# Queries and keys projected from two float32r parts of y and of the weights, with the parts made by GpSimd

### Which function is being tuned?

```python
h = concat([cls, patches @ conv_w + conv_b], 1) + pos_embed   # 64 images, 197 tokens, 128 channels
for i in range(4):
    y = layernorm(h, ln1_w[i], ln1_b[i])
    q, k, v = split(y @ qkv_w[i] + qkv_b[i])                  # 8 heads of 16
    attn = softmax(q @ k.T * 16 ** -0.5)
    h = h + (attn @ v) @ proj_w[i] + proj_b[i]
    y = layernorm(h, ln2_w[i], ln2_b[i])
    h = h + gelu(y @ fc1_w[i] + fc1_b[i]) @ fc2_w[i] + fc2_b[i]
h = layernorm(h, norm_w, norm_b)
h = h + attention_without_weights(layernorm(h))
h = h + experts(layernorm(h))                                 # 8 experts, 1024 tokens each
```

### What does the change do?

q and k are now each computed as three accumulating float32r matmuls, high weight by high y, high weight by low y and low weight by high y. POOL makes the high and low part of the transposed y of each pair; DVE makes those of the weights once a layer. v still takes float32 operands, and is projected first, before the parts are needed: the order through bank 5 is y transposed, v, q, k. In a slot v's projection stands where q's stood (after group 3), q's where k's stood (after group 5), and k's where v's stood (after group 7). ScalarE takes v out after group 4's exponential, q after group 6's, and k after group 0's in the next slot. Centred y no longer has a buffer of its own (`xc`): it is written to `y` and scaled in place, so centring waits for the transposes of the pair before.

```diff
-            wqkv = sb("wqkv", [128, 3 * D])
+            wv = sb("wv", [128, D])
-            xc = sb("xc", [R, 4, D])
+            y_hi = sb("y_hi", [128, W2], f32r)
+            y_lo = sb("y_lo", [128, W2], f32r)
+            w_hi = sb("wqk_hi", [128, 2 * D], f32r)
+            w_lo = sb("wqk_lo", [128, 2 * D], f32r)
...
# POOL
                 def centre(n, j):
+                    wait(pool, yT_ps, n)
...
-                    pool.tensor_tensor(xc[:, :, :], h[:, bass.ds(j * 4, 4), :], mv[:, :, 0:1].to_broadcast([R, 4, D]), ALU.subtract).then_inc(ln_centred, 1)
+                    pool.tensor_tensor(y[:, :, :], h[:, bass.ds(j * 4, 4), :], mv[:, :, 0:1].to_broadcast([R, 4, D]), ALU.subtract).then_inc(ln_centred, 1)
...
+                def y_in_parts(n):
+
+                    wait(pool, qk_ps, n * 2)
+                    pool.wait_ge(yT_ready, n + 1)
+                    pool.sem_inc(passed, 1)
+                    pool.tensor_copy(y_hi[:, :], yT[:, :]).then_inc(y_hi_ready, 1)
+                    pool.wait_ge(y_hi_ready, n + 1)
+                    pool.tensor_tensor(y_lo[:, :], yT[:, :], y_hi[:, :].bitcast(f32), ALU.subtract).then_inc(y_parts, 1)
...
+                        if "kload" in on and "tail" in on:
+                            parts(n + 2, 1, k_loaded)
                         if "norm" in on:
-                            norm(n + 4, k + 4)
+                            deviation(n + 4)
+                            centre(n + 4, k + 4)
                         if "project" in on:
-                            both_parts(n + 3)
+                            y_in_parts(n + 3)
+                        if "norm" in on:
+                            scale(n + 4, k + 4)
+                        if "project" in on:
+                            parts(n + 3, 0, q_loaded)
...
# ACT, in a slot
                         exps(n, 0, on)
+                        if "kload" in on and "tail" in on:
+                            projected(n + 2, 1)
...
                         exps(n, 3, on)
+                        exps(n, 4, on)
                         if "project" in on:
-                            projected(n + 3, 0)
-                        exps(n, 4, on)
+                            values(n + 3, b3)
...
                         exps(n, 6, on)
                         if "project" in on:
-                            projected(n + 3, 1)
+                            projected(n + 3, 0)
                         exps(n, 7, on)
-                        if "project" in on:
-                            values(n + 3, b3)
...
# PE
-                    pe.matmul(ps[:, 5, 0:W2], wqkv[:, i * D:(i + 1) * D], yT[:, :], start=True, stop=True).then_inc(qk_ps, 1)
+                    cut = slice(i * D, (i + 1) * D)
+                    pe.matmul(ps[:, 5, 0:W2], w_hi[:, cut], y_hi[:, :], start=True, stop=False)
+                    pe.matmul(ps[:, 5, 0:W2], w_hi[:, cut], y_lo[:, :], start=False, stop=False)
+                    pe.matmul(ps[:, 5, 0:W2], w_lo[:, cut], y_hi[:, :], start=False, stop=True).then_inc(qk_ps, 1)
...
                         group(3)
                         if "project" in on:
-                            project(n + 3, 0)
+                            project_v(n + 3)
...
                         group(5)
                         if "project" in on:
-                            project(n + 3, 1)
+                            project(n + 3, 0)
...
                         group(7)
                         if "project" in on:
-                            project_v(n + 3)
+                            project(n + 3, 1)
```

More of the change, by code:

```diff
@@ L296, in build @@
             yT_ps, yT_ready = sem("yT_ps"), sem("yT_ready")
+            y_hi_ready, y_parts, w_hi_ready = sem("y_hi_ready"), sem("y_parts"), sem("wqk_hi_ready")
             qk_ps, x_ready, hi_ready, parts_ready = (sem(n) for n in ("qk_ps", "x_ready", "hi_ready", "parts_ready"))
@@ L462, in centre @@
                 def centre(n, j):
+                    wait(pool, yT_ps, n)
                     pool.wait_ge(ln_rstd, n + 1)
                     pool.sem_inc(passed, 1)
-                    pool.tensor_tensor(xc[:, :, :], h[:, bass.ds(j * 4, 4), :], mv[:, :, 0:1].to_broadcast([R, 4, D]), ALU.subtract).then_inc(ln_centred, 1)
+                    pool.tensor_tensor(y[:, :, :], h[:, bass.ds(j * 4, 4), :], mv[:, :, 0:1].to_broadcast([R, 4, D]), ALU.subtract).then_inc(ln_centred, 1)
                 def scale(n, j):
                     hp = h[:, bass.ds(j * 4, 4), :]
-                    wait(pool, yT_ps, n)
                     pool.wait_ge(ln_centred, n + 1)
-                    pool.tensor_tensor(y[:, :, :], xc[:, :, :], rstd[:, :].rearrange("p (t a) -> p t a", a=1).to_broadcast([R, 4, D]), ALU.mult).then_inc(y_ready, 1)
+                    pool.tensor_tensor(y[:, :, :], y[:, :, :], rstd[:, :].rearrange("p (t a) -> p t a", a=1).to_broadcast([R, 4, D]), ALU.mult).then_inc(y_ready, 1)
                     pool.tensor_tensor(hp, hp, bproj[:, :].rearrange("p (a d) -> p a d", a=1).to_broadcast([R, 4, D]), ALU.add).then_inc(hbias, 1)
@@ L524, in layer @@
                                 centre(n1 + NORMS[p], NORMS[p])
+                            if p - 1 in TURNS:
+                                y_in_parts(n1 + TURNS[p - 1])
                             if p - 1 in NORMS:
                                 scale(n1 + NORMS[p - 1], NORMS[p - 1])
-                            if p - 2 in TURNS:
-                                both_parts(n1 + TURNS[p - 2])
+                            if p - 3 in TURNS:
+                                both_parts(n1 + TURNS[p - 3])
                 pool.wait_ge(weights_ready, 1)
@@ L534, in _ @@
                         both_parts(j - 1)
+                    y_in_parts(j)
                 norm(3, 3)
@@ L552, in normed @@
                     wait(act, v_ps, n)
+                    wait(act, y_parts, n)
                     act.activation(yT[:, :], ps[:, 5, 0:W2], ACT.Copy).then_inc(yT_ready, 1)
@@ L671, in layer @@
                             transposed(p + 2)
-                        if more and p - 1 in TURNS:
-                            projected(n1 + TURNS[p - 1], 0)
+                        if more and p - 2 in TURNS:
+                            projected(n1 + TURNS[p - 2], 0)
                         if p + 1 < PAIRS:
@@ L677, in layer @@
                             normed(n1 + TURNS[p])
-                        if more and p - 2 in TURNS:
-                            values(n1 + TURNS[p - 2], TURNS[p - 2])
+                        if more and p - 1 in TURNS:
+                            values(n1 + TURNS[p - 1], TURNS[p - 1])
                         if p + 4 < PAIRS:
                             normed2(p + 4)
-                        if more and p - 1 in TURNS:
-                            projected(n1 + TURNS[p - 1], 1)
+                        if more and p - 2 in TURNS:
+                            projected(n1 + TURNS[p - 2], 1)
                         if more and p == 29:
@@ L691, in _ @@
                     normed(j)
+                    values(j, j)
                     projected(j, 0)
                     projected(j, 1)
-                    values(j, j)
                 maxima(0, 0)
@@ L750, in turn_y @@
                     pe.wait_ge(y_ready, n + 1)
-                    wait(pe, v_ready, n)
+                    wait(pe, x_ready, n * 2)
                     for t in range(4):
@@ L757, in project @@
                     if i == 0:
-                        pe.wait_ge(yT_ready, n + 1)
+                        pe.wait_ge(y_parts, n + 1)
+                        pe.wait_ge(v_ready, n + 1)
                     else:
                         pe.wait_ge(x_ready, n * 2 + 1)
-                    pe.matmul(ps[:, 5, 0:W2], wqkv[:, i * D:(i + 1) * D], yT[:, :], start=True, stop=True).then_inc(qk_ps, 1)
+                    cut = slice(i * D, (i + 1) * D)
+                    pe.matmul(ps[:, 5, 0:W2], w_hi[:, cut], y_hi[:, :], start=True, stop=False)
+                    pe.matmul(ps[:, 5, 0:W2], w_hi[:, cut], y_lo[:, :], start=False, stop=False)
+                    pe.matmul(ps[:, 5, 0:W2], w_lo[:, cut], y_hi[:, :], start=False, stop=True).then_inc(qk_ps, 1)
                 def project_v(n):
-                    pe.wait_ge(x_ready, n * 2 + 2)
+                    pe.wait_ge(yT_ready, n + 1)
                     for t in range(4):
-                        last = pe.matmul(ps[0:R, 5, t * D:(t + 1) * D], yT[:, t * R:(t + 1) * R], wqkv[:, 2 * D:3 * D], start=True, stop=True)
+                        last = pe.matmul(ps[0:R, 5, t * D:(t + 1) * D], yT[:, t * R:(t + 1) * R], wv[:, :], start=True, stop=True)
                     last.then_inc(v_ps, 1)
@@ L874, in transposes @@
                         if p == 0:
-                            pe.wait_ge(v_ready, n0 + PAIRS)
+                            pe.wait_ge(x_ready, (n0 + PAIRS) * 2)
                         else:
@@ L878, in transposes @@
                         if p == 28 and more:
```

(18 more changed lines are left out.)

### What does the profiler show before the change?

How to read it: one execution, slowest core, us unless ns; L and a number is a source line. 1 busy time by engine, 2 the same in 40 slices (tenths; PEclk the granted TensorE clock), 3 DMA queues, 4 the chain that set the end, 5 groups by cost and what they waited for, 6 DMA issues and landing times. The chain is left out here.

```text
span 3175.5 us, 86868 instructions
## 1 busy us (share of the span) xinstructions
PE 2838.8 (89%) x27710; PEld 2091.0 (66%) x27710; DVE 2232.8 (70%) x6033; ACT 1998.1 (63%) x3650; POOL 1530.4 (48%) x1770
## 2 busy tenths in 40 slices
PE   8779999999999999999999999999999977883683
PEld 8746666668666666776666668766666766782462
DVE  7747777768577776877777758777777668886410
ACT  6437777756577776657777756677776658880230
POOL 0245555426355552455555515455553237782586
PEclk9859999989899999999999979999999899995796
DMA  9433333302233332023333311333332001223243
GB/s 339 163 70 86 85 85 85 87 9 40 59 88 82 89 83 65 5 49 86 85 85 85 87 32 17 69 88 85 86 85 72 2 3 32 55 63 41 49 70 32
DMA packets 210774, 228.47 MB, mean 72 GB/s; under 512 B 53928, under 2 KB 196094, under 8 KB 210558
## 3 DMA queue, kind: packets, MB, share of 16 engines
q1 hardware_dynamic: 198968, 216.92, 27.9%
q0 software_dynamic: 11264, 8.66, 2.1%
q10 hardware_dynamic: 326, 0.15, 0.0%
HBM read 50.70 MB, written 17.51 MB: 21 GB/s over the span
## 5 line engine op out<-in xcount | busy, mean ns | idle before, releaser
L1035 DVE TENSOR_REDUCE negmax<-ps 99x4 f32<-99x792 f32 x1024 | 1005.5, 982 | 262.7 <-PE ps L738 257.1
L579 ACT ACTIVATE probs<-ps 99x792 f32<-99x792 f32 x1024 | 847.9, 828 | 338.0 <-PE ps L725 309.6
L725 PE MATMUL ps<-Q,K 49*99 49x198 f32 x4096 | 451.6, 300 | 64.8 <-ACT probs L579 60.2
L782 PE MATMUL ps<-probs,V 99*32 99x198 f32 (+1 forms) x8192 | 472.3, 350 | 0.0
L725 PEld LDWEIGHTS ps<-Q,K 49*99 49x99 f32 x4096 | 265.2, 166 | 231.3 <-ACT probs L579 106.0
L738 PE MATMUL ps<-K,Q 48*99 48x198 f32 x4096 | 377.8, 263 | 10.9 <-DVE negmax L1035 7.8
L478 POOL CAST hi<-xqk 128x396 fp32r<-128x396 f32 x256 | 132.9, 519 | 510.6 <-ACT xqk L558 501.1
L738 PEld LDWEIGHTS ps<-K,Q 48*99 48x99 f32 x4096 | 272.0, 167 | 25.6 <-DVE negmax L1035 14.7
L782 PEld LDWEIGHTS ps<-probs,V 99*32 99x32 f32 (+1 forms) x8192 | 220.8, 112 | 101.4 <-issue 5.1
L480 POOL TENSOR_TENSOR lo<-xqk,hi 128x396 fp32r<-128x396 f32 x256 | 268.0, 1047 | 20.5
L906 PEld LDWEIGHTS ps<-wfc,hid 128*99 128x99 f32 x2048 | 237.4, 167 | 33.5 <-issue 17.7
(11 more groups left out here) (243 smaller groups left out, 5514.8 us busy)
## 6 DMA issues: line engine op xcount, KB each, us to landing
Q<-hi SPq DMA_DIRECT2D x512, 99.0 KB, 3.3
K<-hi SPq DMA_DIRECT2D x512, 99.0 KB, 3.5
xt<-in_x SPq DMA_DIRECT2D x16, 2352.0 KB, 9.8
Q<-lo SPq DMA_DIRECT2D x256, 99.0 KB, 3.5
K<-lo SPq DMA_DIRECT2D x256, 99.0 KB, 3.5
out_dram<-h SPq DMA_DIRECT2D x64, 98.0 KB
table<-r_g SPq DMA_DIRECT2D x64, 98.0 KB
Q<-mT SPq DMA_DIRECT2D x256, 6.2 KB
```

The source lines that it names most:

```text
L579: act.activation(probs[:, 2 * g:2 * g + 2, :], ps[0:R, 0:2, 0:2 * W], ACT.Exp, scale=SCALE).then_inc(probs_ready, 1)
L725: last = pe.matmul(ps[0:R, o, t * W:(t + 1) * W], K[rows, b, c, im * W + t * R:im * W + (t + 1) * R], Q[rows, b, c, im * W:(im + 1) * W], ...
L782: last = pe.matmul(ps[32 * i:32 * i + 32, 4, c * W:(c + 1) * W], V[0:rows_k, b, im * 2 + tk, hd, :], probs[0:rows_k, im * HEADS + hd, tk * ...
L1035: dve.tensor_reduce(negmax[:, im, :, :, c].rearrange("p t o -> p o t"), ps[0:R, 2:4, 0:2 * W].rearrange("p o (t c) -> p o t c", t=2), AX.X ...
```

### How fast was the old version?

| what | before |
|---|---|
| median of 3 runs | 3168.5 us (3164.99 to 3178.24) |
| the profiled execution's own time | 3177.3 us |
| its span | 3175.5 us |
| busy: PE | 2838.8 us, 89% |
| busy: DVE | 2232.8 us, 70% |
| busy: ACT | 1998.1 us, 63% |
| busy: POOL | 1530.4 us, 48% |
| ACT: exponential of one group (L579) | x1024, mean 828 ns, 309.6 us idle before it behind PE L725 |
| ACT: q or k out of PSUM with its bias (L558) | x256, mean 589 ns |
| POOL: high part (L478), low part (L480), 128x396 | x256 each, mean 519 and 1047 ns |
| PE: q or k projection (L761) | 247.7 us busy |
| granted TensorE clock, 300 to 600 us | 1.00 |

### What did the forecast say?

It took TensorE to set the pace in attention slots (busy 13.91 of 14.30 us); 17 to 23 us gained over some 116 slots, about 4 more in MLP phases, about 5 lost at the start: 3148 us, range 3105 to 3185.

### Did it help?

Slower: a run takes 0.98% more time than it did.

The changed kernel took 3197.1 us (median of 4 runs, 3188.7 to 3206.4) against 3166.7 us for the kernel before, run beside it: a ratio of 1.0098, with a 95% interval of 1.0062 to 1.0134. It is slower by 30 us, and above the range that was forecast.

The account below looks back on a forecast made before the run.

Parts of the forecast that it names:

- off the path: GpSimd (POOL) gains 1.57 us a pair, to 9.1 of 14.3; claimed harmless, as y's parts are wanted only after group 5.
- the 4 us of gain booked for the MLP phases: In the MLP phases between layers: about 4 us gained, on top of the attention slots' gain.
- What a float32r projection costs: On TensorE, per projection of q or k: three parts at 0.18 us make 0.54 against 0.77, giving back 0.23.
- v after group 3: In an attention slot, v's 1.05 us where q's 0.77 stood: costs 0.28 us, as TensorE has no slack there.
- q after group 5: In an attention slot after group 5, the float32r projection of q gives back 0.23 us.
- k after group 7: In an attention slot after group 7, TensorE done 0.5 us earlier; exponential's end lets 0.2 to 0.25 us be won.
- The slot as a whole: Sum over one attention slot: 0.15 to 0.2 us shorter, or 17 to 23 us over some 116 slots.
- k's extraction on ScalarE: In an attention slot, k's extraction (0.59 us) between the exponentials of groups 0 and 1: nearly even.
- the strongest way to 3190 us: k's extraction delays group 1's exponential 0.3 us each slot, v's cost paid in full: near 3190 us; slower overall, chance 0.18.
- The start: Where the kernel's first three pairs are started: about 5 us lost.

### Why was the prediction wrong?

It forecast 3148 us and a gain; the kernel took 3197.1 against 3166.7, slower by 1%.

**The main cause.** About 20 of the 30 us are lost in the three MLP phases that prepare the next layer's first pairs. There TensorE had been busy for 42.80 of 42.90 us in a stretch of ten steps; with the change the same stretch took 49.10, with 43.33 busy. With only these phases' projections put back to float32 and to their old order, the stretch took 42.90 again and 19.6 of the 31.1 us of loss were gone (both compared at one granted clock, at 22.6 us for each 0.01, since launches differ by their clock). The failing step was "POOL gains a cast and a subtraction ... off the path, as y's parts are wanted only after group 5", and the 4 us of gain booked for the MLP phases. The first holds for the attention slots: there the parts were begun 2.3 us after the transposed y was out of PSUM (409.50 for 407.24) and were there at 411.1 us, and q's projection began at 413.1, 5.9 us after the transposed y. In an MLP phase TensorE comes to q's projection about as long after the transposed y, 6.4 us (762.88 for 756.45), but GpSimd works in order and has more in its queue: the parts were begun 5.7 us after (762.11), and TensorE waited 1.2 us and at the next pair 2.1. The busy share of GpSimd in an attention slot (9.0 of 14.5 us) said nothing of that. In this stretch of an MLP phase it had been busy for 34.6 of 42.9 us before the change, which the forecast did not look at. Its lateness is not all. Of 5.7 us of waits in the stretch 3.4 are for the parts; 2.3 are for bank 5, which k's projection, now later in the order, holds until just before the next transposes. With the parts made one step earlier the wait for them was gone, but the stretch fell only from 49.2 to 48.6 us: the waits for bank 5 grew by 1.0 us, and the granted clock over the stretch fell from 1.00 to 0.96. At one granted clock 6 us of the 20 came back. How the remaining 14 are shared between bank 5's order and the rest no run took apart.

**What a float32r projection costs.** Forecast 0.54 us against 0.77, 0.23 to win. Measured 0.64 (413.12 to 413.76 in one slot), 0.13 to win: the first of the three takes 0.28 to the next start, only the others 0.18. The embedding's rows show that too (100.02 to 100.29 for the first after transposes); the forecast took the distance inside a run of them for the cost of three. By "FP8 and Floating Point Precision", section "TensorE Precision Notes", of the Trainium skill, true FP32 takes four passes through the array, while the reduced-precision mode reads the 4-byte number and truncates it. The trace agrees in proportion: 0.77 us for float32, 0.18 for one float32r matmul of the same size.

**v after group 3.** Forecast 0.28 us lost, measured 0.18 (1.85 to 2.03 between exponentials): v's projection takes 0.95 us there (409.42 to 410.37), not the 1.05 read for it after group 7. **q after group 5.** Forecast 0.23 won, measured 0.12.

**k after group 7.** Forecast 0.20 to 0.25 won. This sign was wrong in effect: nothing was won. The next group's transposed scores did come 0.17 us earlier, but its scores start 1.84 us after group 7's transposed scores in both kernels: before, TensorE's work and the row maximum of group 7 both ended there, and with the change the maximum is what TensorE waits for. With that maximum moved ahead of another VectorE operation the distance was 1.76. The forecast looked at one of two single-buffered chains, the exponential's.

**The slot as a whole.** Forecast 0.15 to 0.2 us shorter; it came 0.06 longer. That the order and not the arithmetic did this is shown by a kernel with the same float32r parts in the old order q, k, v: 14.15 us a slot, and 11 us under the kernel before at one granted clock (by the launches as they ran 0.9968 of its time, with an interval of 0.9934 to 1.0002). There both short projections stand where TensorE's work sets the gap, each worth its 0.13, and v's long one stands where the maximum would hold a shorter one up.

**k's extraction on ScalarE.** The forecast let it come out even, and named it as the strongest way to 3190 us. The time came near that, but not on that way: with VectorE doing the extraction the slot stayed at 14.46. **The start.** Forecast 5 us lost, measured 3.2 by the first exponential; in the six other kernels that start so it came 1.3 to 2.5 us later than before.

### What carries over to other kernels?

Work moved to an idle engine has to be placed in every phase that uses it: ask for each how long after its input the result is wanted, and what stands before it in that engine's queue; the busy share of another phase does not tell. Where matmuls between two fixed points of a loop get shorter, first find for each place what ends the wait behind it, and put the short ones where it is TensorE itself and the long one where another engine's result hides it. And where runs scatter by the granted clock, compare at equal clock beside the plain ratio, say which is meant, and count gaps in the trace: in slots that a run did not touch their medians repeated to 0.02 us.

### What did the runs show of the hardware?

- The time of a launch follows its mean granted clock: 22.6 us for each 0.01, with 1.6 us left, over 98 runs of eight kernels. Much of it falls in the first slots of a layer: in the kernel before the first took 19.9 to 20.7 us at clocks of 0.50 to 0.58 in three layers, and 12.9 at 1.00 in the fourth.
- A wait can cost more than its length. In the kernel with the parts made earlier TensorE waited 1.66 us for k's extraction, and the granted clock, 1.00 before and in the wait, was 0.67 over the next 5 us, a mixture of its two levels, 2.4 and 1.2 GHz (window view; columns as above):

```profile
764.60:766.40 1.80, 0.14 (x3) 0.04 (x1) 1.80 (x10) 1.45 (x4) 0.73 (x1) 1.00 1.08 136
766.40:771.50 5.10, 5.10 (x24) 3.88 (x25) 1.62 (x12) 2.39 (x6) 1.69 (x3) 0.67 0.49 59
```

  It fell so in all three MLP phases of that kernel (0.96, 0.96 and 0.97 over the ten steps). In the changed kernel the same wait of 2.14 us, for the parts, comes in each of three phases with the same waits before it. The clock stayed at 1.00 behind it in the first two, and fell in the third:

```profile
1991.53:1993.67 2.14, 0.00 (x1) 0.00 (x0) 2.14 (x10) 0.00 (x0) 2.06 (x4) 1.00 1.09 126
1993.67:1998.30 4.63, 4.63 (x24) 3.99 (x25) 1.10 (x3) 2.31 (x5) 4.38 (x6) 0.63 0.43 51
```

  What decided between the two the runs do not show.
- VectorE grew slower beside a busier GpSimd. In the stretch of ten steps its busy time went from 37.05 to 41.17 us while GpSimd's went from 34.61 to 40.95; the scaling of z (L1153, L1123 before) took 608 ns where it had taken 474. The two do not go in step: with the parts made earlier GpSimd was busy for 37.8 us of the same steps and the scaling took 663 ns. "SBUF — State Buffer", section "SBUF: two separate sides", of the Trainium skill says that GpSimd and a VectorE instruction in a two-port mode, or one with two inputs in SBUF against a GpSimd instruction that reads SBUF, share a port pair, which the first to start holds for its whole instruction. The growth agrees with that; no run here took the port apart from the rest.
